# The row addition of a graph layer's messages, with one operand carried through PSUM

## The diff under test

ScalarE copies the edge rows of a chunk, four tiles (512 columns) at a time, into a PSUM bank LIFT, and VectorE adds each such piece to the gathered rows. So the addition reads one operand from SBUF and one from PSUM, and has four instructions a chunk where it had two. There is one bank LIFT: each copy waits for the addition of the piece before it, and each addition for its copy. The first copy stands at the head of ScalarE's turn, the others between its exponentials and the two halves of the relu. VectorE puts its four additions between the steps of the merge, of the last sum of the MLP's output and of the node ratio. To free the bank, the sums DN and the MLP's PM now share one, BK, with three more waits: the copy of the sums waits for the MLP's last product, the sums for the MLP's copy, and the transpose of the window's rows for the merge. GpSimd's wait for a free buffer counts four additions a chunk.

```diff
-        DN = pb("DN")
-        PM = pb("PM")
+        BK = pb("BK")
+        DN, PM = BK[:, 0:2 * P], BK[:, 2 * P:4 * P]
+        LIFT = pb("LIFT")
...
-                    gp.wait_ge(s_add, 2 * (c.k - RING + 1))
+                    gp.wait_ge(s_add, GROUPS * (c.k - RING + 1))
...
-            def relu(c):
-                for n, (a, b) in enumerate(c.halves):
-                    act.wait_ge(s_add, 2 * c.k + n + 1)
+            def lift(c, g):
+                if c.last:
+                    act.wait_ge(s_tail, 16 * 3)
+                else:
+                    act.wait_ge(s_ea[c.slot], 16 * c.rounds(SLOTS))
+                wait_count(act, s_add, c.k * GROUPS + g)
+                a, b = c.spans[g]
+                act.activation(LIFT[:, 0:(b - a) * P], S[:, c.msg, a:b, :].rearrange(tiles_flat), ACT.Copy).then_inc(s_lift, 1)
+
+            def relu(c, n):
+                for a, b in c.halves[n:n + 1]:
+                    act.wait_ge(s_add, c.k * GROUPS + -(-b // 4))
                     act.activation(S[:, c.msg, a:b, :], S[:, c.msg, a:b, :], ACT.Relu).then_inc(s_relu, 1)
...
             def merge_copy(c):
                 act.wait_ge(s_sum, c.k + 1)
+                nb = act.value_load(of(nbi, c.k), min_val=0, max_val=N)
+                wait_count(act, s_o2, c.k)
                 wait_count(act, s_agg, c.k)
...
             def turn(c):
                 m, w, n = c.back(1), c.back(2), c.back(-1)
+                if n.exists():
+                    lift(n, 0)
                 if w.exists():
                     hidden_activate(w.k)
                 if m.exists():
                     merge_copy(m)
                 if c.exists():
                     carry_factor(c)
-                    exponentials(c, range(0, min(2, c.groups)))
+                for g in range(2):
+                    if n.exists() and g + 1 < n.groups:
+                        lift(n, g + 1)
+                    if c.exists():
+                        exponentials(c, range(g, g + 1))
                 if n.exists():
-                    relu(n)
+                    relu(n, 0)
+                    for g in range(3, n.groups):
+                        lift(n, g)
                 if c.exists():
-                    exponentials(c, range(2, c.groups))
+                    exponentials(c, range(2, min(3, c.groups)))
+                if n.exists():
+                    relu(n, 1)
+                if c.exists():
+                    exponentials(c, range(3, c.groups))
...
-            def add_rows(c):
-                v.wait_ge(s_g[c.slot], 16 * (T * c.rounds(SLOTS) - (T - c.tiles)))
...
-                for a, b in c.halves:
-                    v.tensor_tensor(S[:, c.msg, a:b, :], S[:, c.msg, a:b, :], S[:, c.row, a:b, :], ALU.add).then_inc(s_add, 1)
+            def add_rows(c, g):
+                if g == 0:
+                    v.wait_ge(s_g[c.slot], 16 * (T * c.rounds(SLOTS) - (T - c.tiles)))
+                    v.sem_inc(s_turn_dve, 1)
+                for a, b in c.spans[g:g + 1]:
+                    v.wait_ge(s_lift, c.k * GROUPS + g + 1)
+                    v.tensor_tensor(S[:, c.msg, a:b, :], S[:, c.row, a:b, :],
+                                    LIFT[:, 0:(b - a) * P].rearrange("p (j c) -> p j c", c=H), ALU.add).then_inc(s_add, 1)
...
                 if n.exists():
-                    add_rows(n)
+                    add_rows(n, 0)
                 if m.exists():
                     merge(m, nb)
                 if w.exists():
                     finish(w.k, w.par, w.u % XW)
+                if n.exists():
+                    add_rows(n, 1)
                 if m.exists():
                     wait_own(s_mrg, m.k + 1)
-                    aggregate(m.k, base)
+                    ratio_parts(m.k, base)
+                if n.exists():
+                    add_rows(n, 2)
+                if m.exists():
+                    denominator_inverse(m.k)
+                if n.exists():
+                    add_rows(n, 3)
+                if m.exists():
+                    aggregate(m.k)
                     mlp_input(m.k)
...
             def sums(c):
                 pe.wait_ge(s_p, 2 * c.k + 2)
                 wait_count(pe, s_mrg, c.k)
+                wait_count(pe, s_ys, c.k)
...
                 if m.exists():
+                    pe.wait_ge(s_mrg, m.k + 1)
                     hn_transpose(m.k, m.u % XW, m.rounds(XW), m.par, m.rounds(2))
```

More of the change, by code:

```diff
@@ L175, in build @@
         s_g = [sem(f"gathered{q}") for q in range(SLOTS)]
+        s_lift = sem("edge_rows_lifted")
         s_add = sem("rows_added")
@@ L280, in build @@
         tiles_flat = "p j c -> p (j c)"
-        dn = DN[:, 0:2 * P].rearrange("p (a n) -> p a n", a=2)
+        dn = DN.rearrange("p (a n) -> p a n", a=2)
         def of(t, k):
@@ L542, in _ @@
             act.activation(negI[:, :], ident[:, :], ACT.Copy, scale=-1.0).then_inc(s_idt, 1)
-            def relu(c):
-                for n, (a, b) in enumerate(c.halves):
-                    act.wait_ge(s_add, 2 * c.k + n + 1)
+            def lift(c, g):
[9 more added lines that the diff above has]
+                    act.wait_ge(s_add, c.k * GROUPS + -(-b // 4))
                     act.activation(S[:, c.msg, a:b, :], S[:, c.msg, a:b, :], ACT.Relu).then_inc(s_relu, 1)
-                if c.back(-SLOTS).exists():
+                if n and c.back(-SLOTS).exists():
                     indices(c.back(-SLOTS))
@@ L569, in merge_copy @@
                 act.wait_ge(s_sum, c.k + 1)
+                nb = act.value_load(of(nbi, c.k), min_val=0, max_val=N)
+                wait_count(act, s_o2, c.k)
                 wait_count(act, s_agg, c.k)
-                nb = act.value_load(of(nbi, c.k), min_val=0, max_val=N)
                 act.activation(tab[:, :, bass.ds(nb + 1, P - 1)], dn[:, :, 1:P], ACT.Copy).then_inc(s_mcp, 1)
@@ L607, in hidden_activate @@
                 for h in range(2):
-                    ins = act.activation(h2[:, h, :], PM[:, 256 + 128 * h:384 + 128 * h], ACT.Relu,
+                    ins = act.activation(h2[:, h, :], PM[:, H * h:H * (h + 1)], ACT.Relu,
                                          bias=lncol[:, 1, h:h + 1], scale=lncol[:, 0, h:h + 1])
@@ L633, in turn @@
                     hidden_normalise(m.k, m.par)
-            relu(Chunk(0, 0))
+            for g in range(GROUPS):
+                lift(Chunk(0, 0), g)
+            relu(Chunk(0, 0), 0)
+            relu(Chunk(0, 0), 1)
             logits(Chunk(0, 0), 0)
@@ L802, in wait_own, with ratio_parts @@
                 v.sem_inc(s_turn_dve, 1)
-            def aggregate(w, base):
+            def ratio_parts(w, base):
                 D = tab[:, 0, bass.ds(base, P)]
@@ L808, in aggregate, with denominator_inverse @@
                 v.scalar_tensor_tensor(oT[:, 2, :], D, SMEPS, tab[:, 1, bass.ds(base, P)], ALU.mult, ALU.add).then_inc(s_num, 1)
+            def denominator_inverse(w):
                 v.wait_ge(s_den, w + 1)
                 v.reciprocal(oT[:, 1, :], oT[:, 0, :]).then_inc(s_rec, 1)
+            def aggregate(w):
                 v.wait_ge(s_num, w + 1)
@@ L876, in turn @@
                     hidden_guess(m.k)
-            add_rows(Chunk(0, 0))
+            for g in range(GROUPS):
+                add_rows(Chunk(0, 0), g)
             onehot(Chunk(0, 0))
@@ L915, in window @@
                 def window(w, base):
-                    aggregate(w, base)
+                    ratio_parts(w, base)
+                    denominator_inverse(w)
+                    aggregate(w)
                     mlp_input(w)
@@ L992, in hidden_transpose @@
                 pe.wait_ge(s_yn, w + 1)
-                pe.transpose(PM[:, 256:384], yn[:, 0:H], ident[:, :])
-                pe.transpose(PM[:, 384:512], yn[:, H:H2], ident[:, :]).then_inc(s_yT, 1)
+                pe.transpose(PM[:, 0:H], yn[:, 0:H], ident[:, :])
+                pe.transpose(PM[:, H:H2], yn[:, H:H2], ident[:, :]).then_inc(s_yT, 1)
             def project(w):
```

## The computation

```python
hn = relu((h - bn_mean) * rsqrt(bn_var + 1e-5) * bn_weight + bn_bias)     # h = relu(layernorm(x))
msg = relu(hn[src] + edge_attr) + 1e-7                                    # 106,250 x 128
logits = msg * t
ex = exp(logits - segment_max(logits, dst)[dst])
agg = segment_sum(msg * ex / (segment_sum(ex, dst)[dst] + 1e-16), dst)
y = relu(layernorm((agg + hn) @ W1 + b1) * ln_weight + ln_bias)           # 6,250 x 256
out = x + (h + y @ W2 + b2)
```

## Baseline

| | |
|---|---|
| median of three runs | 1227.6 us |
| the profiled execution: its own time, its span | 1226.52 us, 1224.7 us |
| granted TensorE clock | 0.961 |
| busy: VectorE | 1069.8 us (87%) |
| busy: GpSimd | 872.4 us (71%) |
| busy: TensorE, its weight loads | 956.5 us (78%), 753.8 us (62%) |
| busy: ScalarE | 651.6 us (53%) |

### Its profile

How to read it: one execution, slowest core, us unless ns; L and a number is a source line. 1 busy time by engine, 2 the same in 40 slices (tenths; PEclk the granted TensorE clock), 3 DMA queues, 4 the chain that set the end, 5 groups by cost and what they waited for, 6 DMA issues and landing times.

```text
span 1224.7 us, 20881 instructions
## 1 busy us (share of the span) xinstructions
PE 956.5 (78%) x6178; PEld 753.8 (62%) x6178; DVE 1069.8 (87%) x1376; ACT 651.6 (53%) x1462; POOL 872.4 (71%) x851
## 2 busy tenths in 40 slices
PE   0005888888888888988888889888788789798884
PEld 0004675767575776757666667667576667577572
DVE  7937897999898998989989899899899899899872
ACT  4503464655555565555656565555556465555553
POOL 6457777777777777777777777777777777777700
PEclk9999898899998999999999999999999999999997
DMA  9351545454544444444535445454545355454400
GB/s 254 145 171 52 139 125 139 126 153 125 146 128 138 127 136 135 128 139 126 158 106 158 136 127 142 124 143 125 148 111 157 109 155 138 122 141 124 122 24 8
DMA packets 173443, 159.53 MB, mean 130 GB/s; under 512 B 19811, under 2 KB 151411, under 8 KB 173411
## 3 DMA queue, kind: packets, MB, share of 16 engines
q1 hardware_dynamic: 146819, 104.66, 29.3%
q0 software_dynamic: 26592, 54.51, 16.5%
HBM read 148.81 MB, written 10.29 MB: 130 GB/s over the span
## 4 chain that ended last, share of the span: by engine, by line
POOL 27%; PE 25%; DVE 15%; issue 14%; ACT 11%; DMA 6%; ACTq 1%; DVEq 0%; POOLq 0%; SPq 0%
POOL S L491 27%; PE DN L974 6%; PE DN L976 6%; DMA S<-hn_rows,gidx 5%; PE MT L967 4%; ACT MM L554 4%; DVE zM L761 3%; DVE MM L768 3%; PE MT L965 2%; ACT S L547 2%; DVE S L785 2%; PE zM L954 2%; ACT MM L511 1%; ACT ex L565 1%; PE PM L998 1%
## 5 line engine op out<-in xcount | busy, mean ns | idle before, releaser
L491 POOL DMA_INDIRECT S<-hn_rows,gidx x831 | 839.9, 1011 | 269.6 <-issue 247.8
L974 PE MATMUL DN<-OH,ex 128*128 128x128 f32 x1662 | 329.3, 281 | 1.9 <-DVE S L790 1.9
L976 PE MATMUL DN<-OH,S 128*128 128x128 f32 x1662 | 327.4, 279 | 0.0
L974 PEld LDWEIGHTS DN<-OH,ex 128*128 128x128 f32 x1662 | 259.9, 197 | 3.6 <-DVE S L790 3.4
L976 PEld LDWEIGHTS DN<-OH,S 128*128 128x128 f32 x1662 | 258.7, 196 | 0.0
L761 DVE TENSOR_TENSOR_SCAN zM<-cap,MM,zM 128x1920 f32<-128x1920 bf16 (+1 forms) x56 | 234.1, 4180 | 13.0 <-PE zM L954 10.7
L768 DVE TENSOR_TENSOR_SCAN MM<-cap,zM 128x1920 f32<-128x1920 bf16 (+1 forms) x56 | 230.2, 4111 | 1.9
L967 PE MATMUL MT<-MM,negI 128*128 128x512 f32 (+1 forms) x444 | 227.7, 596 | 0.0
L565 ACT ACTIVATE ex<-MT 128x512 f32<-128x512 f32 x222 | 121.3, 567 | 157.2 <-PE MT L967 157.2
L954 PE MATMUL zM<-ident,MM 128*128 128x128 f32 x831 | 121.6, 291 | 80.4 <-ACT MM L554 80.1
L785 DVE TENSOR_TENSOR S<-S 128x1024 f32<-128x1024 f32 (+1 forms) x112 | 123.7, 1146 | 68.5 <-DMA S<-hn_rows,gidx 67.0
(11 more groups left out here) (106 smaller groups left out, 848.0 us busy)
## 6 DMA issues: line engine op xcount, KB each, us to landing
S<-in_edge_attr SPq DMA_DIRECT2D x55, 960.0 KB, 6.1
cap<-cap_row SPq DMA_DIRECT2D x56, 480.2 KB, 4.0
S<-hn_rows,gidx POOLq DMA_INDIRECT x831
xw<-xh_rows SPq DMA_DIRECT2D x56, 64.0 KB, 1.9
hw<-hn_rows SPq DMA_DIRECT2D x56, 64.0 KB
out_rows<-res SPq DMA_DIRECT2D x56, 64.0 KB
S<-in_x SPq DMA_DIRECT2D x4, 768.0 KB, 7.0
xh_rows<-S SPq DMA_DIRECT2D x4, 768.0 KB, 3.3
```

Source lines behind the costliest of these rows:

```text
L491: gp.indirect_dma_start(S[:, c.row, j, :], None, hn_dram[:, :], bass.IndirectOffsetOnAxis(ap=gidx[:, c.slot, j:j + 1], axis=0)).then_inc(s ...
L974: pe.matmul(DN[:, 0:P], ex[:, c.par, j, :], OH[:, c.par, j, :], start=(j == 0), stop=(j == c.tiles - 1), skip_group_check=True)
L976: ins = pe.matmul(DN[:, P:2 * P], S[:, c.msg, j, :], OH[:, c.par, j, :], start=False, stop=(j == c.tiles - 1), skip_group_check=True)
```

## Measured

New time over old: 1.0271, so slower.

The changed kernel took 1261.6 us, the median of four runs (1261.1 to 1262.6), against 1227.5 us before (four runs, 1226.3 to 1232.6): 1.0271 times as long, 95% interval 1.0242 to 1.0300. The profiled execution spans 1259.6 us, where that of before spans 1224.7 us. The mean granted TensorE clock fell from 0.961 to 0.925.

The account below looks back on a forecast made before the run. VectorE's turn, 19.5 to 19.8 us, was to take the pace from GpSimd's 19.2 us. The turn hardly moves from 19.7 us, three end turns cost about 1 us each: 1227 us, 8 in 10 between 1205 and 1246 us.

Parts of the forecast that it names:

- What the additions cost GpSimd: GpSimd's gathers beside additions with both operands in SBUF: 0.45 us a turn, 25 us to free, GpSimd alone about 1202 us.
- VectorE's own turn: VectorE's work per chunk: four additions for two add 0.2 us, copy waits 1.3 to 1.5 us, making 19.5 to 19.8 us.
- VectorE's turn takes over the pace: Which engine sets the turn: VectorE at 19.5 to 19.8 us replaces GpSimd at 19.2 us.
- The shared bank adds little: Sums and MLP in one PSUM bank: the sums' copy is ready about when the first addition ends.
- The strongest way to the other side: Copies come in time, VectorE's turn stays under 19.2 us, GpSimd sets 1204 us; faster by over 0.5% had chance 0.35.
- The slow side: The whole kernel slower than before: chance 0.40, with the 8 in 10 range ending at 1246 us.

## Review

### Why the prediction was wrong

The main cause of the measured 1261.6 us is TensorE's clock. In nearly every turn of the changed kernel (47 in a row, from 177 to 1119 us) it falls to 0.50 (1.2 GHz) over the logit transposes and the first sums, and those lie on a loop of TensorE and ScalarE that thereby became the longest of the kernel. With ten filling transposes a turn, which do no work but keep the clock at 1.00, the changed kernel took 1229.0 us, 33 us less; the same fillers in the kernel before took off about 2 us. Without fillers, the turns of the changed kernel with the fall take 20.48 us in the mean, and three turns without it 19.56, 19.60 and 19.60 us. Why the fall comes in nearly every turn here, and only now and then before, stays open.

Point by point:

- **What the additions cost GpSimd: near in size, its reason only in part.** The forecast was 25 us of gathering time freed, because an addition with both operands in SBUF lengthens gathers, and 1202 us if GpSimd alone set the pace. The gathers came to 808.6 us from 839.9 us, 31 us less, or 973 ns each instead of 1011. But with the copied pieces in SBUF, so that both operands lay there again, the mean was 981 ns: most of the relief came from the additions' cut in four and their new places, and 8 of the 38 ns go with the PSUM operand. The Trainium skill, page "GPSIMD Engine Reference", section "Specifications", says that GpSimd's SBUF interfaces are shared with VectorE, with contention against instructions that have two SBUF inputs. The trace agrees: a gather beside an addition of two SBUF operands took 1.83 us in the kernel before and up to 1.26 us with the pieces in SBUF, while those from 618 to 624 us in the changed kernel, beside additions with a PSUM operand, took 0.94 us. That the changed kernel with fillers and an earlier fourth copy took 1202.8 us is no proof of the 1202 us: VectorE and its waits for copies set that turn.
- **VectorE's own turn: right in size.** The forecast was 19.5 to 19.8 us, from more instructions and waits of 0.3, 0.35 and 0.7 us for the second, third and fourth copy. With the clock kept up it was 19.72 us, with waits of 0.28, 0.33 and 0.48 us, and 1229.0 us where 1227 us had been predicted.
- **"VectorE's turn takes over the pace": wrong, and the step that failed.** The prediction set two engines against each other, GpSimd and VectorE, and left out the loop of sums, MLP product, exponents, ScalarE's ordered work and logit transposes. In the kernel before that loop had no slack against VectorE's unstalled turn of 18.43 us, and this could be read from the trace: VectorE's scan began 0.04 us after the last logit transposes' busy time ended. In the changed kernel the loop took 20.48 us, 0.63 us more in ScalarE's stretch with the fourth copy, and 1.42 us more in the two stages that ran in part at half clock. Without these 1.42 us it would be about 19.1 us, under VectorE's 19.7 (an estimate from the same stages), and VectorE would have set the pace as predicted. So the step failed by the clock.
- **TensorE's clock: the missing term.** The prediction has no term for it. Its mean stood at 0.97 through the middle of the kernel before, with 21 falls in the whole run, and one of them, at 573.3 us, shows the price of such a fall: a turn of 19.05 us instead of 18.43. In the changed kernel TensorE waited 0.75 us for the MLP's input and 0.65 us more for the logits ahead of the fall. With the fourth copy moved earlier the first of these waits was gone, and the clock fell all the same. The busy time of the 4 us ahead of it does not explain it either: 2.60 us in the changed kernel and 2.81 us in the turn of before that fell, against 2.77 us in one that did not. What is shown is that more work on TensorE prevents it: with fillers it was busy 3.65 of 4 us in that stretch and the clock stayed at 1.00. The Trainium skill, page "TensorE: Matmul & The Clock Gate", section "What's actually happening", puts it so: "the default state is throttled, and activity releases the throttle". The run with fillers agrees, mean clock 0.986 against 0.925.
- **"The shared bank adds little": right in cost, wrong in detail.** The sums and the MLP share a PSUM bank in the changed kernel, and the prediction had the copy of the sums ready when the first addition ends. The merge did wait 0.83 us for ScalarE behind the MLP's product. But sharing the bank alone gave 1228.8 us against 1225.2 us, an interval that includes no change, and giving the sums and the MLP a bank each again, with the lifted pieces in SBUF, gave 1261.1 us. The wait was slack of an engine off the longest path.
- **The strongest way to the other side**, copies that come in time and GpSimd setting the pace, was put at 1204 us, faster. The slow side, 1246 us and beyond, had no mechanism in the prediction, and so the range ended too low.

The rival readings fell on the chip. If VectorE's waits for copies had set the turn, moving the fourth copy ahead of a relu half would have saved 32 us; it took away that wait of 0.58 us and the kernel took 1265.0 us. With the clock kept up, the same move took the kernel from 1229.0 to 1202.8 us.

### What to carry to other kernels

Before a handshake is put into a pipeline of several engines, write down every closed loop through the engines, not only the busiest engine, and compare their lengths; a loop within some tenths of a microsecond of the pace can take it over. Where TensorE waits in each turn, check the granted clock stretch by stretch in the changed kernel: here the fall cost 1.4 us in the matmuls of a turn, and the mean of 0.925 hid it. A wait on an engine is a cause only if removing it shortens the turn; here the waits of 0.83 and 0.58 us were taken away one at a time, and neither did while the clock fell.

### What the runs showed of the hardware

The clock's fall is periodic and small in the mean: 0.925 over the whole run stands for full speed most of the turn and 0.50 for about 3.4 us of each 20.48 us. In three kernels with different work in the loop the falls stood 20.48 us apart; with the fourth copy earlier, ScalarE's stretch was 0.16 us shorter and the sums 0.15 us longer at half clock, and the turn stayed. Matmuls of 128 columns in fp32 started 0.21 us apart at half clock instead of 0.11 us (the first sums of the turn against the later ones: 0.43 and 0.22 us a pair). Ten transposes of 0.11 us, 1.1 us of extra work on TensorE per turn, made the kernel 33 us shorter.

Gathers that meet a weighting, which still has two SBUF operands, took up to 1.75 us in the turns looked at of the kernel with fillers and 1.38 us in those of the one without, by where they happened to meet it: mean gathers were 994 ns and 973 ns with the same additions. So the price of such a meeting depends on how the two engines stand to each other in time as well as on the operands.
